# Three graph-network phases: one after the other, or one period per group

## The edit

The three phases L0, L1 and L2 get one common period per group: the steps of L0 for a group, of L1 for an earlier one and of L2 for a still earlier one are merged into one order. For that

- PSUM is dealt out anew: banks 0 to 4 to L0 (x transposed, q and k through bank 4, one half after the other), bank 5 and banks 6 and 7 to L1 and L2, which take turns in them; the layers use 0 and 1, 2, 3, 4 and 5, 6 and 7;
- x of a group stays in one of five SBUF slots through all three phases: it is loaded once and stored once, and adj is loaded once for the three;
- the norms of L1 and L2 are applied by ScalarE (`act_apply`) and not by VectorE (`dve_apply`); L1's leaky step is a relu on ScalarE, one VectorE operation and an add on GpSimd;
- buffers of L1 and L2 move out of `big` into space that the layers use later, so part of the layers' rows and the weights of layer 1 are loaded after L2.

```diff
-START = (-12.81, 357.13, 528.13, 757.98, 1168.58, 1577.50)
-PERIOD = (22.15, 10.60, 12.01, 25.67, 25.77, 25.50)
+START = (0.00, 0.00, 0.00, 682.90, 1087.34, 1494.13)
+PERIOD = (37.44, 37.44, 37.44, 25.27, 25.29, 25.95)
...
-        negm = [sb(f"negm{n}", [P, TT, N], F32R) for n in range(2)]
+        negm = [sb(f"negm{n}", [P, TT, N], F32R) for n in range(3)]
...
+        xth1, xtl1, xth2, xtl2 = (f[:, 1, k, :].rearrange("p (k r) -> p k r", k=KC) for k in range(KC) for f in (f1_h, f1_l))
...
+        fslots = [ur[1], xr[0], xr[1], xr[2], ur[0]]
+
+        def xf(i):
+
+            return fslots[i % 5]
...
         def l0_tensor(pe, i):
+            for o in range(KC):
+                yield
+                if o:
+                    pe.wait_ge(*l0["q_sb"].at(i, 1))
+                else:
+                    pe.wait_ge(*l0["xt_lo"].at(i, 2))
+                    if i == 0:
+                        pe.wait_ge(w_lo, 1)
+                cols(WQ, o).then_inc(l0["q_ps"].sem, 1)
...
         def l1_scalar(act, i):
-                act.activation(ur[i % 2][:, 2 * h:2 * h + 2, :].rearrange("p t d -> p (t d)"), bank[:, 4 + h, :], ACT.Copy).then_inc(l1["h1_sb"].sem, 1)
+                act.activation(wh[:, 2 * h:2 * h + 2, :].rearrange("p t d -> p (t d)"), bank[:, 6 + h, :], ACT.Relu, scale=0.8).then_inc(l1["relu"].sem, 1)
+            yield
+            yield from act_apply(act, n1, i, xf(i), xf(i))
...
         def l1_vector(dve, i):
-                dve.scalar_tensor_tensor(out=uh, in0=uh, scalar=0.2, in1=uh, op0=ALU.mult, op1=ALU.max).then_inc(l1["leak"].sem, 1)
-                dve.wait_ge(*l1["leak"].at(i, h + 1))
-                dve.tensor_tensor(uh, uh, x_slot(1, i)[:, 2 * h:2 * h + 2, :], ALU.add).then_inc(l1["u"].sem, 1)
+                dve.wait_ge(*l1["relu"].at(i, h + 1))
+                dve.scalar_tensor_tensor(out=u[:, 2 * h:2 * h + 2, :], in0=bank[:, 6 + h, :].rearrange("p (t d) -> p t d", t=2), scalar=0.2,
+                                         in1=u[:, 2 * h:2 * h + 2, :], op0=ALU.mult, op1=ALU.add).then_inc(l1["t"].sem, 1)
...
-            dve_apply(dve, n1, i, u, u)
+            dve_shift(dve, n1, i)
...
         def l1_gpsimd(pool, i):
+            pool.wait_ge(*l1["t"].at(i, 2))
+            pool.tensor_tensor(xf(i)[:, :, :], xf(i)[:, :, :], wh, ALU.add).then_inc(l1["u"].sem, 1)
...
         def l2_sync(sp, i):
             yield
-            load_x(sp, 2, i)
-            yield
-            load_adj(sp, 2, i)
-            yield
             sp.wait_ge(*n2.z.at(i, TT))
-            sp.dma_start(tiles(xs[2])[i], ur[i % 2][:, :, :]).then_inc(st_u[i % 2], 16)
+            sp.dma_start(tiles(xs[0])[i], xf(i)[:, :, :]).then_inc(f_st[i % 5], 16)
```

More of the change, by code:

```diff
@@ L40 @@
 WQ, WK, WV, WO, W2T, W2M = range(6)
-R_WI, R_WJ, R_G1, R_B1, R_G2, R_B2 = 0, L, 2 * L, 3 * L, 4 * L, 5 * L
-ROWS = 6 * L
+R_WI, R_WJ, R_G1, R_B1, R_G2, R_B2 = range(6)
+RL = 6
+ROWS = RL * L
 LAG = 2
@@ L83 @@
     "scalar": (
[L84 to L91, removed]
[8 rows of a table added]
     ),
     "vector": (
[8 rows of a table removed]
[8 rows of a table added]
     ),
     "gpsimd": (
[L104 to L109, removed]
+        (12.29, 38.01, 67.90),
+        (79.49, 99.52),
+        (139.02, 143.63),
+        (-39.09, 34.41, 55.53, 66.57, 73.45, 90.21, 94.53),
+        (-33.63, 43.53, 56.16, 77.36, 83.29, 90.01, 93.63),
+        (101.35,),
     ),
     "sync": (
[L112 to L117, removed]
+        (-9.05, 13.83, 48.38),
+        (),
+        (142.82,),
+        (-44.95, -40.26, 3.17, 86.40),
+        (-43.15, -43.15, 8.50, 68.61),
+        (106.19,),
     ),
@@ L141, in swapped @@
         return ap[i * R:(i + 1) * R, :].rearrange("(q t b n) d -> t b n q d", q=2, t=2, b=2)[t2, b]
-    xs = [nc.dram_tensor(f"xs{n}", x.shape, F32, kind="Internal").ap() for n in range(5)]
-    srcs = [x] + xs
+    xs = [nc.dram_tensor(f"xs{n}", x.shape, F32, kind="Internal").ap() for n in range(L)]
     C_FB, C_BETA1, C_G1 = 0, L * FC, L * (FC + KC)
@@ L198, in gnn_kernel @@
         ssj = sb("ssj", [P, TT])
-        emx = sb("emx", [P, TT])
-        esm = sb("esm", [P, TT])
+        emx, emx1, emx2 = (sb(f"emx{n}", [P, TT]) for n in range(3))
+        esm1, esm2 = (sb(f"esm{n}", [P, TT]) for n in (1, 2))
+        esm = [sb(f"esmy{n}", [P, TT]) for n in range(2)]
         class Norm:
@@ L226, in gnn_kernel @@
[L226 to L230, removed]
@@ L231, in gnn_kernel @@
-        n0, n1, n2, na, nf, nt = (Norm(n) for n in ("n0", "n1", "n2", "na", "nf", "nt"))
+        l1 = signals("l1", mask=2, xt_ps=2, xt_hi=2, xt_lo=2, wh_ps=2, wh_sb=2, s_sb=2, eyes=1, e_ps=1, e_add=1, e_leak=1,
+                     e_max=1, e_sub=1, e_exp=1, e_sum=1, e_inv=1, p_norm=2, agg_ps=2, relu=2, t=2, u=1)
+        l2 = signals("l2", xt_ps=2, xt_hi=2, xt_lo=2, h_ps=2, ha_ps=2, h_sb=2, ha_sb=2, hr_ps=1, hr_sb=2, ex=4, v=1, u=1)
+        ly = signals("ly", mask=1, adjf=2, xt_ps=2, xt_hi=2, xt_lo=2, dot=2, eyes=1, e_leak=1, u1=4,
+                     f_ps=FC, gelu=FC, g_hi=FC, g_lo=FC, used=FC, hb=2, u2=2, aff=2, x3=16, u3=1, x2=64)
@@ L233, in gnn_kernel @@
+        a2, at = (signals(name, e_ps=1, e_add=1, e_max=1, e_sub=1, e_exp=1, e_sum=1, e_inv=1, pt_ps=1, pt_sb=1, agg_ps=1) for name in ("a2", "at"))
+        n0, n1, n2 = (Norm(n) for n in ("n0", "n1", "n2"))
         x_in = [sem(f"x_in{n}") for n in range(3)]
         adj_in = [sem(f"adj_in{n}") for n in range(2)]
-        st_u = [sem(f"st_u{n}") for n in range(2)]
+        f_in = [sem(f"f_in{n}") for n in range(5)]
+        f_st = [sem(f"f_st{n}") for n in range(5)]
         st_2 = [sem(f"st_2{n}") for n in range(2)]
@@ L256, in gnn_kernel @@
         val_sw = v4(5).rearrange("p (t d) -> p t d", t=TT)
[L257 to L262, removed]
+        xth1, xtl1, xth2, xtl2 = (f[:, 1, k, :].rearrange("p (k r) -> p k r", k=KC) for k in range(KC) for f in (f1_h, f1_l))
+        late = lambda n: row[:, RL + 4 * n:RL + 4 * n + 4, :].rearrange("p t d -> p (t d)")
+        h_t, ha_t = (late(n).rearrange("p (c r) -> p c r", c=KC) for n in range(2))
+        val2 = late(2).rearrange("p (q b d) -> p q b d", q=2, b=2)
+        ry = late(2).rearrange("p (t d) -> p t d", t=TT)
+        ey = u2b[:, :, :]
+        wh = junk[:, :, :]
         x2 = v4(5).rearrange("p (q b d) -> p q b d", q=2, b=2)
@@ L457, in rows_vector @@
             dve.wait_ge(r_in, 32)
-            dve.tensor_tensor(row[:, R_B1:R_B1 + L, :], row[:, R_B1:R_B1 + L, :], b2_rows, ALU.add).then_inc(r_in, 1)
+            dve.tensor_tensor(row[:, R_B1, :], row[:, R_B1, :], b2_rows[:, 0, :], ALU.add).then_inc(r_in, 1)
+            for l in range(1, L):
+                if l == 1:
+                    yield
+                    dve.wait_ge(r_late, 16)
+                b1 = row[:, RL * l + R_B1, :]
+                dve.tensor_tensor(b1, b1, b2_rows[:, l, :], ALU.add).then_inc(r_late, 1)
         def prep_tensor(pe):
@@ L574, in rows_ @@
-            def rows_(w, hi, lo, b):
-                for t in range(TT):
-                    for k in range(KC):
-                        ins = split3(pe, bank[:, b + t // 2, (t % 2) * D:(t % 2 + 1) * D], hi[:, k, t * P:(t + 1) * P],
-                                     lo[:, k, t * P:(t + 1) * P], ws_h[:, w, k, :], ws_l[:, w, k, :], k == 0, k == KC - 1)
-                    yield t, ins
-            cols(WQ, 6).then_inc(l0["q_ps"].sem, 1)
-            yield
-            pe.wait_ge(*l0["q_sb"].at(i, 2))
@@ L584, in l0_tensor, with cols, rows_ @@
-            cols(WK, 6).then_inc(l0["k_ps"].sem, 1)
+            def cols(w, o):
+                for k in range(KC):
+                    ins = split3(pe, bank[:, 4, :], ws_h[:, w, k, o * P:(o + 1) * P], ws_l[:, w, k, o * P:(o + 1) * P],
+                                 xth[0][:, k, :], xtl[0][:, k, :], k == 0, k == KC - 1)
+                return ins
+            def rows_(w, hi, lo, b, t):
+                for k in range(KC):
+                    ins = split3(pe, bank[:, b + t // 2, (t % 2) * D:(t % 2 + 1) * D], hi[:, k, t * P:(t + 1) * P],
+                                 lo[:, k, t * P:(t + 1) * P], ws_h[:, w, k, :], ws_l[:, w, k, :], k == 0, k == KC - 1)
+                return ins
@@ new lines, in l0_tensor @@
+            for o in range(KC):
+                yield
+                if o:
+                    pe.wait_ge(*l0["k_sb"].at(i, 1))
+                else:
+                    pe.wait_ge(*l0["q_sb"].at(i, 2))
+                cols(WK, o).then_inc(l0["k_ps"].sem, 1)
+            for h in range(2):
+                yield
+                if i:
+                    pe.wait_ge(*l0["o_lo"].at(i - 1, h + 1))
+                else:
+                    pe.wait_ge(w_lo, 2)
+                    pe.wait_ge(coled, 1)
+                for t in (2 * h, 2 * h + 1):
+                    ins = rows_(WV, xth[0], xtl[0], 0, t)
+                ins.then_inc(l0["v_ps"].sem, 1)
@@ L605, in l0_tensor @@
             ins.then_inc(l0["s_ps"].sem, 1)
-            yield
-            if i == 0:
```

(192 more changed lines are left out.)

528 lines of the change are left out of this document (234 added, 294 removed), and 34 rows, old and new, of the table DUE.

## The computation

```python
x = _layernorm(x + L0(x, adj))   # 8-head masked attention, relu, output projection
x = _layernorm(x + L1(x, adj))   # Wh = x@W; e = leaky(s_i + s_j), masked, softmax over axis 1; leaky(P @ Wh)
x = _layernorm(x + L2(x, adj))   # h = x@W.T + b; scores = (h@attn) @ h.T, masked softmax; elu(P @ h)
x = _layernorm(x + L3(x, adj))   # 3 layers: additive attention, norm, FF 256-1024-256 with gelu, norm
```

## Baseline

| what | value |
| --- | --- |
| time, median of 3 runs | 2087.05 us (2081.67 to 2089.55) |
| time of the profiled execution | 2083.57 us, span 2081.6 us |
| busy: PE, DVE, ACT, POOL | 91%, 74%, 61%, 43% |
| mean granted TensorE clock | 0.951 |
| moved by DMA | 172.50 MB |

### Profiler output for the unedited kernel

The page is one execution under the profiler, slowest core; times in us unless marked ns, Lnnn a source line. Parts: engine busy times, 40 slices in busy tenths (PEclk is TensorE's granted clock), DMA queues, the critical chain, the costliest instruction groups (busy, mean ns, idle before and its releaser), DMA issues.

```text
span 2081.6 us, 42462 instructions
## 1 busy us (share of the span) xinstructions
PE 1888.0 (91%) x16304; PEld 1630.6 (78%) x16304; DVE 1543.4 (74%) x4278; ACT 1264.8 (61%) x2191; POOL 894.4 (43%) x633
## 2 busy tenths in 40 slices
PE   6898989867779994999999999999999999999995
PEld 5777777656667772888888888888888788888885
DVE  1566767779997777777777777777777788888874
ACT  1345454533236663677777677777777677777774
POOL 0001100022334544355555555555555566665654
PEclk7899999998789996999999999999999999999998
DMA  4222222323333333122222222222212223333321
GB/s 144 80 75 83 78 68 75 98 84 108 125 101 117 120 115 111 47 67 67 66 67 72 74 92 82 86 68 67 67 54 67 76 57 87 87 87 87 87 64 59
DMA packets 198505, 172.50 MB, mean 83 GB/s; under 512 B 58144, under 2 KB 194336, under 8 KB 198176
## 3 DMA queue, kind: packets, MB, share of 16 engines
q1 hardware_dynamic: 198304, 169.79, 27.8%
HBM read 111.04 MB, written 50.33 MB: 78 GB/s over the span
## 4 chain that ended last, share of the span: by engine, by line
PE 49%; ACT 4%; DVE 3%; DMA 2%; SPq 1%; issue 1%; POOL 0%; POOLq 0%; ACTq 0%; DVEq 0%
PE bank L276 15%; PE bank L278 14%; PE bank L277 14%; PE bank L948 2%; PE bank L503 2%; DMA out<-big 1%; DMA out<-u2b 1%; ACT ws_h L1198 1%; ACT bank L1191 1%; PE bank L1125 1%; SPq L1332 1%; ACT ur L544 1%; DVE ws_l L1266 1%; DVE nf_stat L517 1%; ACT u2b L544 0%
## 5 line engine op out<-in xcount | busy, mean ns | idle before, releaser
L276 PE MATMUL bank<-f_h,ws_h 128*128 128x256 f32 x1536 | 438.9, 286 | 0.4 <-DVE ws_l L1266 0.4
L278 PE MATMUL bank<-f_h,ws_l 128*128 128x256 f32 x1536 | 428.5, 279 | 0.0
L277 PE MATMUL bank<-f_l,ws_h 128*128 128x256 f32 x1536 | 428.0, 279 | 0.0
L1266 DVE TENSOR_TENSOR ws_l<-bank,ws_h 128x512 fp32r<-128x512 f32 x384 | 263.7, 687 | 216.1 <-ACT ws_h L1198 215.2
L1191 ACT ACTIVATE bank<-bank,ffb 128x512 f32<-128x512 f32 x384 | 253.1, 659 | 257.7 <-PE bank L278 255.0
L276 PE MATMUL bank<-xt_h,f_h 128*128 128x512 f32 x768 | 317.7, 414 | 6.6 <-DVE ws_l L1266 4.2
L277 PE MATMUL bank<-xt_l,f_h 128*128 128x512 f32 x768 | 302.9, 394 | 0.0
L278 PE MATMUL bank<-xt_h,f_l 128*128 128x512 f32 x768 | 301.8, 393 | 0.0
L276 PEld LDWEIGHTS bank<-f_h,ws_h 128*128 128x128 f32 x1536 | 288.1, 188 | 13.3 <-DVE ws_l L1266 0.8
L277 PEld LDWEIGHTS bank<-f_l,ws_h 128*128 128x128 f32 x1536 | 288.7, 188 | 12.0
L278 PEld LDWEIGHTS bank<-f_h,ws_l 128*128 128x128 f32 x1536 | 288.2, 188 | 0.0
(11 more groups left out here) (189 smaller groups left out, 4461.0 us busy)
## 6 DMA issues: line engine op xcount, KB each, us to landing
xr<-xs SPq DMA_DIRECT2D x80, 512.0 KB, 5.0
xs<-ur SPq DMA_DIRECT2D x48, 512.0 KB, 4.5
big<-xs SPq DMA_DIRECT2D x192, 128.0 KB, 2.9
adji<-adj_in SPq DMA_DIRECT2D x96, 128.0 KB, 4.8
stage<-w SPq DMA_DIRECT2D x18, 512.0 KB, 4.9
xr<-x_in SPq DMA_DIRECT2D x16, 512.0 KB, 4.0
big<-big SPq DMA_DIRECT2D x32, 256.0 KB, 3.7
xs<-big SPq DMA_DIRECT2D x16, 512.0 KB, 4.1
```

The costliest lines, as they stand in the source:

```text
L276: pe.matmul(out_ap, lh, rh, start=first and start, stop=False, skip_group_check=True)
L277: pe.matmul(out_ap, lh, rl, start=False, stop=False, skip_group_check=True)
L278: return pe.matmul(out_ap, ll, rh, start=False, stop=last, skip_group_check=True)
L1266: dve.tensor_tensor(gl[:, m % GSLOTS, :], bank[:, f % 2, :], f32(gh[:, m % GSLOTS, :]), ALU.subtract).then_inc(ly["g_lo"].sem, 1)
```

## A guess before measuring

TensorE alone was to bind the merged phases at 39.5 us a group; layers starting at 725 not 801.5 us (77 earlier) and about 8 us of hand-over gap gave -85 us, so 2002 us, range 1962 to 2048 us.

## On the chip

Faster: a run takes 4.2% less time than it did.

| | before | after |
| --- | --- | --- |
| time, median of 4 runs | 2084.36 us (2080.66 to 2089.55) | 1997.67 us (1995.77 to 1999.11) |
| ratio | | 0.958, 95% interval 0.956 to 0.961 |
| profiled execution, span | 2083.57 us, 2081.6 us | 1998.14 us, 1996.4 us |
| busy: PE, DVE, ACT, POOL | 91%, 74%, 61%, 43% | 93%, 75%, 67%, 44% |
| mean granted clock | 0.951 | 0.971 |

What follows compares the result with a forecast made beforehand.

Steps and rivals of the forecast that it cites:

- TensorE alone would set the merged period: Merged first three phases: with VectorE shedding the norms, only TensorE binds, its work 39.8 us a group.
- a group takes 39.5 us: Merged first three phases, 16 groups: one period of 39.5 us a group, against 46.8 us before.
- a little: Merged period: a higher clock takes a little off TensorE's 39.8 us, PSUM waits put some back, giving 39.5 us.
- relieving VectorE frees TensorE: Merged phases: VectorE sheds the norms it applied, eight operations or 3.8 us a group, so TensorE alone binds.
- filling and draining cost 40 us: Start and end of the merged stretch: filling and draining three stages costs some 40 us, part under the layers' start.
- the first mask stays at 52.9 us: Start of attention: the layers' start was reckoned from 52.9 us, as 52.9 + 16 x 39.5 + 40 = 725 us.
- the gap at the hand-over to the layers closes by 8 us: Hand-over, 790 to 840 us, where TensorE works only 21.0 of 50 us: about 8 us of the gap close.
- The sum of -85 us: Whole kernel: layers begin 77 us earlier and about 8 us of the hand-over gap close, giving 2002 us.
- The way to the slower side: Attention's projections share one PSUM bank, fixed orders stall: 48 us a group, about 2140 us; chance of slower 0.07.

## Afterwards

### Why the prediction was right

The main cause of the 87 us is that the waits in which TensorE stood still in one phase are filled with its work of the others. Before, the three phases took 46.8 us a group, 23.2 in attention, 11.0 in L2 and the other 12.5 in L1 and the hand-overs; TensorE was busy in 39.8 us of these and idle in 7.0. In L1 it was busy 36 of 50 us and waited mostly for the low halves of x from VectorE. After, a group takes 39.2 us at the steady pace, with TensorE busy in 36.7 and idle in 2.5. So 4.5 of the 7.6 us a group are idle time that was filled, and 3.1 are the same work done faster, by an estimate below through the higher granted clock. Merging alone, with VectorE's work left as it was, took 2033.9 us, 46 us below the kernel before. The lighter VectorE gives some 36 us more inside the merged order, part of which is a wait that stood later in that run than the data asked for. With the phases left apart the lighter VectorE, in an order not tuned for it, made the kernel 19 us slower, and cutting the traffic between the phases there changed nothing (2079.6 for 2080.1 us).

Point by point:

- **That TensorE alone would set the merged period: right.** Twelve more matmuls a group, 1.4 us at the spacing that the trace shows, made the kernel 23 us slower, all of 16 x 1.4 us, and the steady period 1.4 us longer.
- **That a group takes 39.5 us: right within 0.3 us; it takes 39.2.** The prediction let a higher clock take off "a little" of TensorE's 39.8 us and waits put some back. Both are there, and larger than "a little": TensorE's busy time fell by 3.1 to 36.7 us a group with the same work, and 2.5 us of idle time came on top. The granted clock was 0.93 in attention and 0.82 in L1, where TensorE often stood still, and is 1.00 throughout the merged stretch. Estimated from these clocks, 20.5 x 0.07 + 9.1 x 0.18 = 3.1 us a group, all of the fall. The Trainium skill, in "TensorE: Matmul & The Clock Gate", section "Back-to-back issue gap", puts isolated matmuls at the full clock N/2.4 + 2.5 ns apart, an estimate of 109 ns for 256 columns; the trace shows about 120 ns in the stream of the V product, a tenth more.
- **That relieving VectorE frees TensorE: right in direction, wrong in its measure.** The prediction counted the norms, 3.8 us a group, as load taken off VectorE. In the merged order VectorE is not full: with all its work back it was busy 83% of the time. What counts is which of its operations TensorE waits for. With the leaky step alone back on VectorE, 1.4 us of work a group, the kernel took 2022.5 us, 25 us more; with the norms alone, 3.4 us of work, 2011.1 us, 13 us more. TensorE's new waits in the two traces, 1.36 and 0.73 us a group, account for 22 and 12 us of that. In the first, TensorE waited for VectorE's add although the PSUM banks that it needed had been emptied by ScalarE before.
- **That filling and draining cost 40 us: too much; they took 24.5 us.** The layers' first mask comes that long after the first attention mask and 16 steady periods, for one because the first groups came 34.9 us apart and not 39.2. **That the first mask stays at 52.9 us: wrong,** it came at 64.6 us, 12 us given back.
- **That the gap at the hand-over to the layers closes by 8 us: wrong.** From the layers' first mask to the end it is 1280.1 us in both kernels. The gap moved: TensorE loses 45 us between 640 and 790 us, at clocks of 0.81 to 0.86, where it had lost 29 between 790 and 840 us; part of the 45 is the drain.

The sum of -85 us against -87 measured (-85 between the two profiled executions) is partly luck: 5 us more from the period and 15 from filling and draining, 12 less from the later start and 8 less from the hand-over. The way to the slower side that the prediction named, 48 us a group through stalls on a PSUM bank that several products share, is in the trace only in small: TensorE waits for ScalarE to empty such banks for 1.6 us a group (16.6 us in 400), never over 1.0 us at a time.

### What to carry to other kernels

When phases follow one another and each is held by another engine, running them in one period lets the busiest engine fill its own waits; reckon the gain a group as the sum of the phases' times, less the busiest engine's work at the clock it gets when it hardly stops, less the waits that stay (here 46.8 - 36.7 - 2.5 = 7.6 us), and take filling, draining and a later start off the total (here 36 of 121 us). After that, look no longer at how full the other engines are but at which of their operations the leading engine waits for: here each microsecond of such waits cost about a microsecond a group, while 3.4 us of the norms' work cost 0.8. When work moves from one engine to another, look whether each wait still stands at the last reader of what it guards. Relief given to an engine before such a merger can be worth nothing, as in the order tested here, so it has to be judged together with it.

### What the runs showed of the hardware

The spacing of matmuls, not their listed duration, is their price on TensorE: products of 256 columns last 0.28 us each in the trace and start 0.12 us apart at a granted clock of 1.00; the twelve added a group made the steady period 1.4 us longer and not 12 x 0.28 = 3.4 us.
